# Input loads of a layer-norm stage spread over two DMA queues, and a second store buffer in the V projection

## The edit

Every odd tile's load in stage A is issued by ScalarE in place of SyncE, at the same place in the program's order, and with the same wait. `vout` gets a second slot, and the add into it waits for the store of two tiles ago.

```diff
                     dep = [t_ln[st - 4]] if st >= 4 else []
-                    t_ld[st] = P.do("sync",
+                    t_ld[st] = P.do("sync" if st % 2 == 0 else "scalar",
                                     lambda s, st=st, b3=b3: s.dma_start(
                         out=xin[:, b3, :],
                         in_=x_seq[st * 128:(st + 1) * 128, :]),
...
-                nc.sbuf_tensor("vout", [128, 1, H * D], BF16) as vout,
+                nc.sbuf_tensor("vout", [128, 2, H * D], BF16) as vout,
...
-                    dep_st = [t_vst[st - 1]] if st >= 1 else []
+                    dep_st = [t_vst[st - 2]] if st >= 2 else []
                     t_evac[st] = P.do("vector", lambda v, par=par: v.tensor_tensor(
-                        vout[:, 0, :],
+                        vout[:, par, :],
...
-                    t_vst[st] = P.do("sync", lambda s, st=st: s.dma_start(
+                    t_vst[st] = P.do("sync", lambda s, st=st, par=par: s.dma_start(
                         out=v_nat[st * 128:(st + 1) * 128, :],
-                        in_=vout[:, 0, :]),
+                        in_=vout[:, par, :]),
```

## The computation

```python
x = x + _layernorm(attn(_layernorm(x), Wq, bq, Wk, bk, Wv, bv, Wo, bo))  # 16 heads of 128, causal
x = x + _layernorm(ffn(_layernorm(x), weight, w_scale, bias))            # int8 quantized linear layer

def _layernorm(x, axis=-1, eps=1e-5):
    m = jnp.mean(x, axis=axis, keepdims=True)
    v = jnp.var(x, axis=axis, keepdims=True)
    return (x - m) / jnp.sqrt(v + eps)

v = jnp.einsum('btc,hcd->bhtd', x, Wv) + bv[None, :, None, :]
```

## Baseline

| what | value |
|---|---|
| time of the kernel, median of 2 runs (us) | 4462.42 (4430.21 to 4494.64) |
| profiled execution, its time (us) | 4432.66 |
| profiled execution, its span on the slowest core (us) | 4431.1 |
| spans of the 8 cores (us) | 4413.8 to 4431.1 |
| TensorE busy | 2535.2 us, 57% |
| VectorE busy | 1184.9 us, 27% |
| ScalarE busy | 1027.7 us, 23% |
| share of the chain that ended last: PE, DVE, ACT | 51%, 15%, 8% |

### Profiler output for the unedited kernel

How to read it: one execution, slowest core, us unless ns; L and a number is a source line. 1 busy time by engine, 2 the same in 40 slices (tenths; PEclk the granted TensorE clock), 3 DMA queues, 4 the chain that set the end, 5 groups by cost and what they waited for, 6 DMA issues and landing times.

```text
span 4431.1 us, 33380 instructions; the slowest of 8 cores (4413.8 to 4431.1 us)
## 1 busy us (share of the span) xinstructions
PE 2535.2 (57%) x11248; PEld 1110.9 (25%) x11248; DVE 1184.9 (27%) x1946; ACT 1027.7 (23%) x1682; POOL 152.3 (3%) x44
## 2 busy tenths in 40 slices
PE   0000059997877778877777788786432242215554
PEld 0000024443333333333333333332111111102222
DVE  0128101110332222233322222333133333311122
ACT  0000000000443334444433334444011111101111
POOL 0000000000000000000000000000000000003333
PEclk9999999998888889988888899888666676657777
DMA  9997740002000101100001101100411211153433
GB/s 131 134 209 263 172 90 38 38 39 65 18 13 24 24 24 24 25 24 15 12 23 24 24 24 24 25 5 5 152 57 66 70 63 65 58 123 76 95 95 85
DMA packets 351209, 282.23 MB, mean 64 GB/s; under 512 B 321090, under 2 KB 321090, under 8 KB 337474
## 3 DMA queue, kind: packets, MB, share of 16 engines
q1 hardware_dynamic: 273220, 204.59, 16.1%
q0 software_dynamic: 3072, 41.94, 6.9%
q10 hardware_dynamic: 74752, 33.57, 3.1%
HBM read 191.92 MB, written 117.44 MB: 70 GB/s over the span
## 4 chain that ended last, share of the span: by engine, by line
PE 51%; DVE 15%; ACT 8%; another core or an unknown queue 6%; issue 5%; ACTq 5%; SPq 4%; POOL 3%; DMA 3%; DVEq 1%; POOLq 0%
PE ps_b L362 10%; PE ps_v L264 10%; PE ps_b L380 6%; PE ps_b L515 6%; PE ps_c L701 6%; PE ps_b L520 5%; PE ps_b L473 5%; ACTq L805 4%; DVE bn6b L630 3%; DVE bn L184 2%; DVE t L408 2%; ACT P_sb L484 2%; SPq L220 2%; ACT kT L370 2%
## 5 line engine op out<-in xcount | busy, mean ns | idle before, releaser
L484 ACT ACTIVATE P_sb<-ps_b,negb 128x512 bf16<-128x512 f32 (+3 forms) x1280 | 685.7, 641 | 109.3 <-PE ps_b L473 106.9
L701 PE MATMUL ps_c<-big,yTj 128*128 128x512 bf16 x1024 | 251.6, 412 | 479.3 <-DMA yTj<-yt_hb 479.3
L515 PE MATMUL ps_b<-P_sb,v_sb 128*128 128x512 bf16 (+3 forms) x1280 | 460.2, 360 | 63.3 <-DVE P_sb L492 49.7
L264 PE MATMUL ps_v<-wv_all,xT 128*128 128x512 bf16 x2048 | 444.0, 380 | 46.2 <-DMA wv_all<-wv_r 46.2
L362 PE MATMUL ps_b<-xT,wkh 128*128 128x512 bf16 x2048 | 446.5, 380 | 23.4 <-DMA wkh<-wk_bf 23.4
L520 PE MATMUL ps_b<-P_sb,ones_sq 128*128 128x512 bf16 (+3 forms) x1280 | 455.9, 360 | 0.0
L473 PE MATMUL ps_b<-qT,kT 128*128 128x512 bf16 (+3 forms) x1280 | 429.4, 363 | 6.6 <-DVE negb L448 6.6
L826 PE MATMUL ps_c<-big,qTj 128*128 128x512 bf16 x1024 | 236.5, 396 | 313.5 <-DMA qTj<-q_h 313.5
L236 PE MATMUL ps_v<-bv_sb,ones_f 1*128 1x512 f32 x8 | 7.2, 1069 | 552.3 <-DMA xT<-xln_h 552.3
L380 PE MATMUL ps_b<-xT,wqh 128*128 128x512 bf16 x1024 | 260.7, 422 | 80.9 <-ACT kT L370 80.9
L264 PEld LDWEIGHTS ps_v<-wv_all,xT 128*128 128x128 bf16 x2048 | 200.8, 98 | 290.4 <-issue 50.1
(11 more groups left out here) (76 smaller groups left out, 1549.8 us busy)
## 6 DMA issues: line engine op xcount, KB each, us to landing
xin<-x_seq SPq DMA_DIRECT2D x48, 1024.0 KB, 8.3
xln_h<-xlnb ACTq DMA_DIRECT2D x32, 512.0 KB, 8.5
v_nat<-vout SPq DMA_DIRECT2D x32, 512.0 KB, 2.6
v_sb<-v_nat SPq DMA_DIRECT2D x512, 32.0 KB, 1.9
x_h<-x1b SPq DMA_DIRECT2D x16, 1024.0 KB, 3.9
x1c<-x_h SPq DMA_DIRECT2D x16, 1024.0 KB, 9.1
out<-att SPq DMA_DIRECT2D x16, 1024.0 KB, 6.1
wq_bf<-wq_r POOLq DMA_DIRECT2D x1, 8192.0 KB, 86.7
```

The source lines that it names most:

```text
L264: tmm = P.do("tensor", lambda t, par=par, kc=kc, ncc=ncc, st=st: t.matmul(ps_v[:, par * 4 + ncc, :], xT[:, kc, st * 128:(st + 1) * 128], w ...
L484: t_e = P.do("scalar", lambda sc, i2=i2, qoff=qoff: sc.activation(P_sb[:, i2, qoff:512], ps_b[:, i2, qoff:512], AF.Exp, bias=negb[:, :], s ...
L515: P.do("tensor", lambda t, par=par, kt=kt, qcp=qcp, qoff=qoff, first=first, is_last=is_last, i2=i2: t.matmul(ps_b[:, 4 + qcp, qoff:512], v ...
L701: tmm = P.do("tensor", lambda t, jp=jp, hc=hc, ncc=ncc: t.matmul(ps_c[:, jp * 4 + ncc, :], yTj[:, jp, hc, :], big[:, hc, ncc * 512:(ncc + ...
```

## Timing with the edit

Run time went up by 3.4%.

| | before | after |
|---|---|---|
| time, median (us) | 4432.53 (10 runs) | 4584.24 (11 runs) |
| ratio to before, with 95% interval | | 1.0335, 1.0281 to 1.0389 |
| span of the profiled execution (us) | 4431.1 | 4580.7 |
| transposes start, the end of stage A (us) | 464.0 | 613.5 |
| from there to the end (us) | 3967.1 | 3967.2 |

The kernel became 3.35% slower. In the two profiled executions, each on its slowest core, the span grew by 149.6 us, stage A by 149.5 us, and everything behind it by 0.1 us. So the question is only where stage A lost 149.5 us. The table's last row answers nearly all of it: 412.2 - 264.1 = 148.1 us more waiting for loads.

A forecast was written before the change was run, and what follows sets the result against it. Weight conversions filling the DMA engines were taken to bound stage A until about 304 us, then VectorE at 6.02 us a tile; 130 + 8 = about +138 us on 4430 to 4460 us gave 4580 us, between 4530 and 4630.

The forecast's parts named there:

- The mechanism: Stage A: an odd load, behind the previous tile's store in ScalarE's stream, loses its lead, so VectorE waits for all of it.
- The sum: Stage A's delay: 130 us for odd tiles plus 8 us during the weight conversions, about +138 us.
- its rival: Stage A, from the experiments: the second hardware queue itself costs, through contention or dearer issue on ScalarE; no chance given.
- A wait of about 10 us for each odd tile: Stage A after the conversions: VectorE waits 8.3 to 11.4 us, say 10, for each odd tile's load.
- Thirteen odd tiles, 130 us: Stage A after about 304 us: thirteen of tiles 7 to 31 are odd and expose 130 us of waiting.
- 0 to 15 us while the conversions run: Stage A until about 304 us: five or six tiles come through instead of seven, costing 0 to 15 us more.
- All later stages move by the whole delay: After stage A: transposes wait for the last store, so every later stage shifts by the full delay, about +138 us.
- Nothing from the second slot of vout: Stage V's add: it waits for TensorE alone, 416.8 us over 32 tiles, never for a store; worth nothing.
- The strongest way to the other side: Stage A: faster landing exposes only 65 us, about 4510 us, not slower by 2%; chance of within 2% 0.14.

## Looking back

### Why the prediction was right

The forecast was 4580 us, 4530 to 4630, and slower by over 2% with a chance of 0.84. The kernel took 4584.24 us, 1.0335 times as long as before. The mechanism was the one forecast. The sum was +138 us and stage A grew by 149.5 us; that 4580 lies only 4 us off is partly luck, because the starting time was put at 4430 to 4460 us and was 4432.53.

**The main cause.** Every odd tile's load was moved into ScalarE's instruction stream, behind the store of the tile before. The store waits for that tile's scaling on VectorE, so the load cannot go earlier, and VectorE waits for the whole of it. Before, loads ran up to four tiles ahead. The number that shows it: in stage A VectorE waited 412.2 us for loads in place of 264.1, 148.1 us more, and the stage ended 149.5 us later. Two runs tell the cause from its rival. With the odd loads still on ScalarE's queue, but issued as soon as their slot was free, the kernel took 4439.11 us, where the kernel before took 4431 to 4441. With all loads on SyncE's queue, but the odd ones held until the previous tile was scaled, it took 1.0186 times as long as before. The lost lead alone makes 92.6 of the 148.1 us of additional waiting. The other 55.5 us need both the lost lead and the second queue. By the traces some 40 us of it are that each odd load then shares the DMA engines with an even load issued at the same moment on the other queue, where on one queue it stands first and the wait is 6.8 us in place of 10.5. The second queue without a lost lead costs nothing that shows.

The Trainium skill, "DMA: Bandwidth & Descriptors", section "Issuing engines are not separate DMA queues", says that transfers started by different engines run on the same 16 DMA engines, and that spreading them saves only the time to issue them. The traces agree: the run with both queues and the lead kept was no faster than the kernel before, and an issue took 0.33 us on SyncE, a small part of the 6.02 us of a tile.

**A wait of about 10 us for each odd tile.** The forecast took 8.3 us to landing as the low end and added 3.1 us of DMA work for the even load issued at the same moment as the high end. The mean of all 14 waits was 10.05 us: 10.5 us for the twelve with an even load beside them, 8.34 and 6.22 us for the last two without one. With all loads on one queue, and the odd load first in it, the wait was 6.8 us. So sharing with the even load adds 3.7 us, near the 3.1 us of the forecast, but 8.3 us was not the floor that it was added to. That was the landing time in the kernel before, where loads were issued every 6.02 us, so that each was still under way when the next was issued; whether this is why they took longer was not tried. The estimate of 10 us came out right because the two bounds lay on either side of it: the base was too high, and 10 was taken from below the upper bound. That is luck.

**Thirteen odd tiles, 130 us.** The term was a little short: there were 14 such waits, and they sum to 140.7 us. The fourteenth is tile 5, which the forecast had counted as through before the conversions ended.

**0 to 15 us while the conversions run.** It was 7.4 us, where the sum used 8. The way was as told, ScalarE's queue carrying two stores and a load for a pair, but each transfer took 47 to 53 us and not 40: a store and a load landed 94 us after the store's issue (34.59 to 128.57 us), two stores and a load 158 us after the first store's (134.69 to 292.55 us), of which VectorE waited 151.91 us. Five tiles came through by 304 us, the lower of the two numbers forecast, and the conversions ended earlier, as forecast: 289.3 us from issue to landing, against 299.9 before.

**All later stages move by the whole delay.** From the first transpose to the end it was 3967.1 us before and 3967.2 us after.

**Nothing from the second slot of vout.** The add waited 416.8 us for TensorE before, never for a store, and with the second slot alone the ratio was 1.0000 (0.9988 to 1.0013).

**The strongest way to the other side** was that two queues draw more from the DMA engines than one, a load lands in about 5 us, and the kernel takes 4510 us. With an even load on the other queue the odd loads landed after 9.2 to 10.3 us. Only the last two, with no even load beside them, came nearer, after 7.80 and 5.69 us.

### What to carry to other kernels

A DMA issued from a compute engine's stream inherits that engine's order: ask not which queue has room, but what stands ahead of the issue in the stream and what that waits for. If loads are to move to a second engine, move their place in the program too, to the first point at which their buffer is free. If a load that is waited for goes out together with one that is not, try it first in the same queue: here the wait was then 6.8 us and not 10.5. Count buffers as lead only as far as the issuing stream really runs ahead: here four slots were still there, and half of the tiles had a lead of none.

### What the runs showed of the hardware that was not expected

While the conversions of the weights, on GpSimd's queue, fill the DMA engines, size hardly sets the time of a transfer. In the run with all loads on SyncE's queue, the odd ones held until the previous tile was scaled, VectorE waited 49 to 50 us for each of the three odd 1 MB loads of that part, which had nothing ahead of them in their queue. The DMA view of that run, 0 to 290 us, has for the 0.5 MB stores, on the other queue:

```profile
q0 software_dynamic: 928, 32.51, 88.1%
...
xln_h<-xlnb ACTq DMA_DIRECT2D x5, 512.0 KB, 50.4
```

The stage's first load, issued at 2 us, was there sooner, after 34.9 us of waiting. After the conversions a store had 1.2 us of DMA work and a load 3.1 us, in the kernel before. What a transfer costs in that part is thus near to a fixed price for each turn through a queue, and the number of transfers queued behind each other counts more than their bytes. Why the price is what it is was not tried.

With the odd loads on ScalarE's queue and their lead kept, VectorE's waits in that part moved from loads to stores, and their sum stayed nearly the same: 264.1 us before, 268.9 us then. The last conversion landed after 299.9 us before and after 303.3 us then. So the conversions seem to hold this part, however the loads are spread; no run without them was made.
